# Histogram of special edges taken chunk by chunk, with experts set between its chunks

## What was changed

The work of a round is cut into its eight chunks. For a chunk, `pull` finds the eights of four segments, `strike` removes them, `digits` splits the 32 values, and `low_hot` and `high_hot` make the one-hots. In the fixed rounds `pull` of the next chunk is issued ahead of the one-hots of the present one, and its `strike` and `digits` behind them. The key now carries the destination plus 128 rather than plus 1; the high digit comes from a scaling and a rounding in float, and the low digit from one multiply-add, four instructions a chunk on 32 columns where there were five a round on 256. The high digit is then one larger, so its one-hot is compared with the values 1 to 64. On TensorE and ScalarE, two quarters of experts stand ahead of the first chunk and one behind each of the 48 fixed chunks; none stand ahead of the loop. That is 50 quarters in this stretch where there were 42; the eight come from those that ran behind the lists' ranks. The loop's rounds run the same helpers chunk by chunk.

```diff
--- before.py
+++ after.py
@@ -675,7 +675,7 @@
 PRE_PAIRS = PAIRS // 2
 LOOPED = PAIRS - PRE_PAIRS - DIRECT
 PRE_NODES = (0, 0, 0, 1, 1, 1, 1, 1, 1, 1, 1, 1, 1, 2, 2, 2)
-PRE_ROUND = 6
+PRE_HEAD = 2
 PRE_LISTS = 27
 PRE_UNIT = 14
 IN_SCAN = 60
@@ -1155,20 +1155,20 @@
                 pre(PRE_NODES[b])
                 heads(b)
 
-            def histogram(s_at):
+            def histogram(s_at, beside=0):
                 for q in range(RC // HIST):
                     pe.wait_ge(s_one, s_at(q))
                     for j in range(HIST):
                         ins = pe.matmul(hist, one_lo[:, q % 2, :, j], one_hi[:, q % 2, :, j], start=False, stop=False,
                                         skip_group_check=True)
                     ins.then_inc(s_hist, 1)
+                    pre(beside)
 
             pe.wait_ge(s_hsb, NBLK)
             pe.matmul(hist, zero[:, :], zero[:, 0:NT], start=True, stop=False, skip_group_check=True)
+            pre(PRE_HEAD)
             for r in range(ROUNDS0):
-                pre(PRE_ROUND)
-                histogram(lambda q: r * (RC // HIST) + q + 1)
-            pre(PRE_ROUND)
+                histogram(lambda q: r * (RC // HIST) + q + 1, 1)
             pe.wait_ge(s_round, 1)
             n = pe.value_load(n_round[0:1, 0:1], min_val=1, max_val=SEG // 8)
             with pe.Fori(0, n) as i:
@@ -1308,8 +1308,7 @@
                         act.wait_ge(s_tT[k], 16)
                         load_tokens(k)
                 pre(PRE_NODES[b])
-            for r in range(ROUNDS0 + 1):
-                pre(PRE_ROUND)
+            pre(PRE_HEAD + ROUNDS0 * (RC // HIST))
             pre(PRE_LISTS)
             pre(UNITS0)
             pre(PRE_UNIT + 6)
@@ -1409,7 +1408,7 @@
                 dve.scalar_tensor_tensor(code[:, cols], ia[:, :], CODE_BASE, ib[:, :], ALU.bitwise_or, ALU.bitwise_or)
                 then(dve.scalar_tensor_tensor(fb[:, :], ia[:, :], float(M - 1), fa[:, :], ALU.is_equal, ALU.mult))
                 then(dve.tensor_tensor(fa[:, :], fa[:, :], fb[:, :], ALU.subtract))
-                dve.scalar_tensor_tensor(key[:, cols], dst[:, s, :], 1.0, fb[:, :], ALU.add, ALU.mult)
+                dve.scalar_tensor_tensor(key[:, cols], dst[:, s, :], float(P), fb[:, :], ALU.add, ALU.mult)
                 then(dve.tensor_scalar(ic[:, :], fa[:, :], -1.0, None, ALU.mult))
                 dve.tensor_reduce(lsegs[:, c * (ECH // LSEG):(c + 1) * (ECH // LSEG)],
                                   fa[:, :].rearrange("p (s w) -> p s w", w=LSEG), AX.X, ALU.add)
@@ -1444,36 +1443,67 @@
             then(dve.tensor_reduce(tot[:, 1:2], segs[:, :], AX.X, ALU.max))
             dve.nop().then_inc(s_tot, 1)
 
-            def round_of_eights(hist_at):
-                for q in range(EC // SEG):
+            EIGHTS = HIST // 8
+
+            def pull(c):
+                for q in range(EIGHTS * c, EIGHTS * c + EIGHTS):
                     ins = dve.max(cand[:, 8 * q:8 * q + 8], key[:, SEG * q:SEG * q + SEG])
-                then(ins)
-                for q in range(EC // SEG):
+                return ins
+
+            def strike(c):
+                for q in range(EIGHTS * c, EIGHTS * c + EIGHTS):
                     part_of = key[:, SEG * q:SEG * q + SEG]
                     ins = dve.match_replace(part_of, cand[:, 8 * q:8 * q + 8], part_of, 0.0)
-                then(ins)
-                then(dve.tensor_scalar(ia[:, 0:RC], cand[:, :], -1.0, None, ALU.add))
-                then(dve.tensor_scalar(ib[:, 0:RC], ia[:, 0:RC], P - 1, None, ALU.bitwise_and))
-                dve.tensor_copy(lo[:, :], ib[:, 0:RC])
-                then(dve.tensor_scalar(ic[:, 0:RC], ia[:, 0:RC], 7, None, ALU.arith_shift_right))
-                then(dve.tensor_copy(hi[:, :], ic[:, 0:RC]))
-                for q in range(RC // HIST):
-                    hist_at(q)
-                    cols = slice(HIST * q, HIST * q + HIST)
-                    dve.tensor_tensor(one_lo[:, q % 2, :, :], iota3[:, :, :],
-                                      lo[:, cols].unsqueeze(1).to_broadcast([P, P, HIST]), ALU.is_equal)
-                    dve.tensor_tensor(one_hi[:, q % 2, :, :], iota3[:, 0:NT, :],
-                                      hi[:, cols].unsqueeze(1).to_broadcast([P, NT, HIST]), ALU.is_equal).then_inc(s_one, 1)
+                return ins
+
+            def digits(c):
+                cols = slice(HIST * c, HIST * c + HIST)
+                then(dve.tensor_scalar(fa[:, cols], cand[:, cols], -(P - 1) / 2, 1.0 / P, ALU.add, ALU.mult))
+                then(dve.tensor_scalar(fa[:, cols], fa[:, cols], ROUND, ROUND, ALU.add, ALU.subtract))
+                dve.tensor_copy(hi[:, cols], fa[:, cols])
+                then(dve.scalar_tensor_tensor(lo[:, cols], fa[:, cols], -float(P), cand[:, cols], ALU.mult, ALU.add))
+
+            def low_hot(c):
+                cols = slice(HIST * c, HIST * c + HIST)
+                return dve.tensor_tensor(one_lo[:, c % 2, :, :], iota3[:, :, :],
+                                         lo[:, cols].unsqueeze(1).to_broadcast([P, P, HIST]), ALU.is_equal)
+
+            def high_hot(c):
+                cols = slice(HIST * c, HIST * c + HIST)
+                return dve.tensor_tensor(one_hi[:, c % 2, :, :], iota3[:, 1:NT + 1, :],
+                                         hi[:, cols].unsqueeze(1).to_broadcast([P, NT, HIST]), ALU.is_equal)
+
+            def round_of_eights(hist_at):
+                for c in range(RC // HIST):
+                    then(pull(c))
+                    then(strike(c))
+                    digits(c)
+                    hist_at(c)
+                    low_hot(c)
+                    high_hot(c).then_inc(s_one, 1)
 
             EACH = RC // HIST
             for k in range(2):
                 dve.wait_ge(s_tT[k], 16 * (NBLK // 2))
             dve.wait_ge(s_iota, 16)
-            for r in range(ROUNDS0):
-                def before(q):
-                    if r * EACH + q >= 2:
-                        dve.wait_ge(s_hist, r * EACH + q - 1)
-                round_of_eights(before)
+            then(pull(0))
+            then(strike(0))
+            digits(0)
+            for z in range(ROUNDS0 * EACH):
+                if z >= 2:
+                    dve.wait_ge(s_hist, z - 1)
+                c, ahead = z % EACH, (z + 1) % EACH
+                more_rounds = z + 1 < ROUNDS0 * EACH
+                if more_rounds:
+                    pulled = pull(ahead)
+                    pulled.then_inc(s_vec, 1)
+                    steps[0] += 1
+                low_hot(c)
+                high_hot(c).then_inc(s_one, 1)
+                if more_rounds:
+                    dve.wait_ge(s_vec, steps[0])
+                    then(strike(ahead))
+                    digits(ahead)
             dve.wait_ge(s_top, 1)
             then(dve.tensor_scalar(ia[:, 0:1], top2[:, 1:2], 7.0 - 8.0 * ROUNDS0, 8.0, ALU.add, ALU.max))
             then(dve.tensor_scalar(n_round[:, 0:1], ia[:, 0:1], 3, None, ALU.logical_shift_right))
```

## What the kernel has to compute

```python
def _forward(x, edge_index, W_gat, att_src, att_dst, b_gat, ln_gamma, ln_beta, W1, b1, W2, b2):
    M = Bc * Nc                                   # 8192 tokens here (8 x 32 x 32), D = 256
    x_flat = x.reshape(M, Dc)
    h = (x_flat @ W_gat).reshape(M, HEADS, NUM_EXPERTS)
    loops = jnp.arange(M, dtype=edge_index.dtype)
    src = jnp.concatenate([edge_index[0], loops])  # 1,048,576 edges, endpoints in 0..65535
    dst = jnp.concatenate([edge_index[1], loops])
    e = jax.nn.leaky_relu(a_src[src] + a_dst[dst], negative_slope=0.2)
    e_max = jax.ops.segment_max(e, dst, num_segments=M)
    ee = jnp.exp(e - e_max[dst])
    denom = jax.ops.segment_sum(ee, dst, num_segments=M)
    alpha = ee / (denom[dst] + 1e-16)
    agg = jax.ops.segment_sum(h[src] * alpha[:, :, None], dst, num_segments=M)...
    scores = _layernorm(agg, ln_gamma, ln_beta).reshape(M, HEADS, NUM_EXPERTS).mean(1)
    topk_s, topk_i = jax.lax.top_k(scores, TOP_K)
    w = jax.nn.softmax(topk_s, axis=-1)
    for ei in range(NUM_EXPERTS):                 # 4 experts, each on every token
        g = jnp.where(topk_i == ei, w, 0.0).sum(-1)
        hh = jax.nn.gelu(x @ W1[ei] + b1[ei], approximate=False)
        out = out + g[..., None] * (hh @ W2[ei] + b2[ei])
    return out
```

## Where the time went without the edit

| | |
|---|---|
| time, median of 3 | 4730.82 us (4730.08 to 4730.88) |
| the profiled execution's own time | 4733.05 us |
| its span in the profile | 4731.2 us |
| TensorE busy | 4165.0 us (88%) |
| VectorE busy | 3212.1 us (68%) |
| ScalarE busy | 1321.1 us (28%) |
| TensorE idle until the high one-hots were made, both layers | 20.2 us, 4 times, longest 9.9 |
| VectorE idle before low one-hots, until the histogram freed a buffer | 57.5 us, 84 times |
| VectorE idle until ScalarE's exponential in the edge window, first layer | 22.3 us, once |
| TensorE idle before up products, until the GELU | 38.7 us, 6 times |

### One profiled run, no edit

How to read it: one execution, slowest core, us unless ns; L and a number is a source line. 1 busy time by engine, 2 the same in 40 slices (tenths; PEclk the granted TensorE clock), 3 DMA queues, 4 the chain that set the end, 5 groups by cost and what they waited for, 6 DMA issues and landing times. The chain is left out here.

```text
span 4731.2 us, 58554 instructions
## 1 busy us (share of the span) xinstructions
PE 4165.0 (88%) x20740; PEld 2396.8 (51%) x20740; DVE 3212.1 (68%) x6178; ACT 1321.1 (28%) x1761; POOL 1114.3 (24%) x1132
## 2 busy tenths in 40 slices
PE   5999999999848999989999883856899998999976
PEld 2333333333235788645555542644687755555544
DVE  3676666766587999974743177869799887490246
ACT  2555555555423011102222210213211111223221
POOL 1111111111100000047673400000000017675610
PEclk9999999999858677899999996867777799999988
DMA  3000000000043001111333375225100011234348
GB/s 126 10 28 28 19 10 28 28 19 10 32 157 128 28 28 36 54 28 55 87 71 85 109 261 174 81 97 168 60 31 33 28 63 37 65 80 77 87 153 296
DMA packets 270884, 354.07 MB, mean 75 GB/s; under 512 B 35210, under 2 KB 233226, under 8 KB 269328
## 3 DMA queue, kind: packets, MB, share of 16 engines
q1 hardware_dynamic: 153936, 178.05, 11.2%
q10 hardware_dynamic: 83904, 148.92, 9.5%
q0 software_dynamic: 32768, 23.36, 3.4%
HBM read 234.87 MB, written 115.35 MB: 74 GB/s over the span
## 5 line engine op out<-in xcount | busy, mean ns | idle before, releaser
L1100 PE MATMUL l_pu<-l_tt,l_w 128*128 128x512 f32 x2048 | 1032.9, 630 | 66.7 <-ACT l_hid L1255 38.7
L1113 PE MATMUL l_pd<-l_w,l_hid 128*128 128x256 f32 x4096 | 1032.5, 395 | 0.0
L1255 ACT ACTIVATE l_hid<-l_pu,l_b 128x512 f32<-128x512 f32 x512 | 351.2, 687 | 1799.2 <-PE l_pu L1100 1796.8
L1113 PEld LDWEIGHTS l_pd<-l_w,l_hid 128*128 128x128 f32 x4096 | 743.7, 191 | 145.0 <-issue 3.4
L370 DVE TENSOR_TENSOR at_pr<-at_ps,at_decay 128x1024 f32<-128x1024 f32 x512 | 604.0, 1217 | 196.0 <-PE at_ps L491 194.9
L298 ACT ACTIVATE at_ab<-at_pr 128x1024 f32<-128x1024 f32 x512 | 537.2, 1055 | 524.0 <-DVE at_pr L370 501.3
L1100 PEld LDWEIGHTS l_pu<-l_tt,l_w 128*128 128x128 f32 x2048 | 411.0, 204 | 377.8 <-issue 351.1
L1162 PE MATMUL l_ph<-l_one_hi,l_one_lo 128*128 128x64 bf16 x3584 | 442.6, 302 | 20.2 <-DVE l_one_hi L1465 20.2
L1162 PEld LDWEIGHTS l_ph<-l_one_hi,l_one_lo 128*128 128x128 bf16 x3584 | 440.4, 148 | 22.8 <-DVE l_one_hi L1465 21.8
L1047 POOL DMA_INDIRECT l_g<-hs_rows,l_i_src x336 | 317.2, 944 | 144.0 <-issue 101.8
L491 PE MATMUL at_ps<-at_qr,at_kr 32*128 32x512 f32 x2048 | 318.5, 642 | 23.2 <-DVE at_pr L370 11.8
(11 more groups left out here) (326 smaller groups left out, 4624.1 us busy)
## 6 DMA issues: line engine op xcount, KB each, us to landing
l_tt<-tT ACTq DMA_DIRECT2D x132, 512.0 KB, 3.2
ys<-l_yst ACTq DMA_DIRECT2D x112, 512.0 KB, 3.0
l_yb<-ys SPq DMA_DIRECT2D x112, 512.0 KB, 8.7
at_xt<-in_x SPq DMA_DIRECT2D x16, 1024.0 KB, 5.3
l_xt<-x SPq DMA_DIRECT2D x32, 512.0 KB, 4.0
tT<-l_xnT ACTq DMA_DIRECT2D x32, 512.0 KB, 4.2
l_xo<-x SPq DMA_DIRECT2D x32, 512.0 KB, 4.9
x<-at_xt SPq DMA_DIRECT2D x8, 1024.0 KB, 4.3
```

The costliest lines, as they stand in the source:

```text
L1100: ins = pe.matmul(ps_u[q % 2][:, :], w1[:, (k // 16) % 2, c, P * q:P * q + P], tt[:, s, c, :], start=(c == 0), stop=(c == KK - 1))
L1113: ins = pe.matmul(out, hid[:, k % 2, c, P * r:P * r + P], w2[:, q % 2, c, :], start=False, stop=(c == MB - 1), skip_group_check=True)
L1255: act.activation(hid[:, k % 2, q, :], ps_u[q % 2][:, :], ACT.Gelu, bias=b1[:, k // 16, q:q + 1]).then_inc(s_act, 1)
```

## Measured

The edit cost 2.6% of the run time.

The kernel takes 4851.95 us after the change (median of 8, 4849.27 to 4853.62), against 4730.78 us before: a ratio of 1.0256, 95% interval 1.0245 to 1.0267. That is 121 us more, nearly twice the 64 us that were forecast, and 12 us above the range.

The account below looks back on a forecast made before the run. TensorE was taken to bound the kernel where the change acts. Terms per layer summed as -4 + 16 + 9 + 23 = +44 us, but +32 was taken as likeliest: 4795 us in all, range 4735 to 4840.

Parts of the forecast that it names:

- The direction, and what bounds the stretch: Fixed rounds: TensorE sets the pace at 7.8 us a chunk and quarter, VectorE near 7.2; chance of slower 0.76.
- The start: Before each layer's first chunk: it is ready about 20 us earlier, and the 9.9 us idle shrinks by some 4 us.
- The clock: Fixed rounds: some 40% of 48 short histogram stretches drop the clock, 1.7 us each, +23 us net a layer.
- The way named to end faster: Clock never falls in the mixed stretch (-10 us a layer), seventh round's idle covered: about 4715 us; chance of faster 0.16.
- The data-dependent round: Seventh round, its six covering quarters lost: TensorE idles about 3.2 us a chunk from the third on, +16 us a layer.
- The exponential: After the list work: ScalarE reaches its exponential 31 us earlier relative to VectorE, waits 9 us, TensorE behind it: +9 us a layer.

## Review

### Why the change cost 121 us, and where the prediction was wrong

The main cause is TensorE's clock in the mixed stretch. Each time the granted clock falls to 0.50 (1.2 GHz) during or just after histogram, the next four up products take 2.9 to 3.7 us in place of 1.9. Before the change this happened six times a layer in the fixed rounds, once a round. With a quarter behind each of 48 chunks of 3.93 us it happens at 26 of them. A chunk with its quarter takes 8.68 us where 7.78 us (3.93 + 3.85) is the cost at the full clock: 43 us a layer, against the 11 us that the slow restarts cost before (rounds of 56.5 us where the work is 31.5 us of histogram and 23.1 us of experts). That is 32 us a layer net, 64 us in all. With the same work cut finer, half a quarter behind each half chunk, the clock was 1.00 for all of the 365 us and 300 us looked at in the two layers, and the kernel took 4771.25 us in place of 4851.95 us. With two quarters behind every second chunk, all 24 returns to experts a layer were slow, nearly as many as the 26, and the kernel took 4841.56 us, nearly as long. What makes the clock fall is shown only so far: the stretches of experts were always cut or joined together with those of histogram.

The other terms, per layer: 15.8 us of idle in the data-dependent round, 15 us at the exponential, and 4 us gained at the start. The sum is 32 + 15.8 + 15 - 4 = 59 us, or 118 us in two layers, against 121 us measured.

Point by point:

- **The direction, and what bounds the stretch: right.** TensorE sets the pace in the fixed rounds, and VectorE, at 7.09 us a chunk (7.2 were estimated), waits for it, 132.6 us in both layers. Its fewer digit instructions earn nothing there.
- **The start: right.** The idle before the first chunk fell from 9.9 to 5.8 us (from 8.3 to 4.0 us in the second layer), where 4 us less were forecast.
- **The clock: the mechanism was right, the term mis-sized.** It was put at 23 us net a layer, from a clock that falls at 40% of the 48 chunks and costs 1.7 us each time; it measured 32 us. The price was right: each slow start costs 1.6 us by the chunk distances (9.40 against 7.79 us). The count was not: 26 of the 48 chunks in each layer, 54%, are followed by a slow quarter. The forecast then took 32 us a layer in place of its own sum of 44 us, because this term "may be smaller". No row supported that discount, and it alone cost 24 us of the 57 us of error. The way named to end faster, a clock that never falls in the mixed stretch, did not come; its own terms (10 and 4 us gained a layer, 9 lost, the idle of the data-dependent round covered) give 4721 us, not the 4715 that were stated.
- **The data-dependent round: the size was right (16 us, measured 15.8), the reason only in part.** It rightly set VectorE's 7.2 us a chunk against TensorE's 3.96, but took it that the six quarters which this round has lost would have covered the difference. With six quarters put back ahead of it the five gaps of about 3.2 us stayed; with VectorE's work there also done a whole round at a time they were gone, and the kernel took 4836.75 us, 29 us less than with the quarters alone (4866.17 us). VectorE makes a chunk in 7.1 to 7.3 us and may be only two chunks ahead, because there are two one-hot buffers; no work put in front of the round changes this.
- **The exponential: the mechanism was right, the term too small.** It was put at 9 us, which is 31 us of moved quarters less the 22.3 us that VectorE had waited for ScalarE. That wait held 2.6 us in which ScalarE loaded its table and computed the exponential (1.28 + 1.32 us), so only 19.7 us of it were slack; VectorE's result that ScalarE needs also came 2.7 us later (588.0 us behind the end of the histogram in place of 585.3 us), and TensorE restarted at the low clock after its 13.4 us of idle, 1.9 us more. Together that is 15 us in the first layer. With the exponential of the edge window and the ranks for the next one put later by the same eight quarters, the kernel took 4816.60 us, 35 us less.

With half quarters and these later positions together the kernel took 4740.61 us, 8.8 us above the kernel before as it ran beside it (4731.85 us). The stretch from its first quarter to the end of the data-dependent round tells where these are: it takes 439.4 and 439.2 us in the two layers, against 404.6 and 403.8 us before and 30.8 us for the quarters that moved in, which is 8.6 us more. TensorE's idle time before histogram is 24 us more there (44.2 against 20.2 us, both layers); the difference, some 15 us, is what the slow restarts that are gone gave back.

Of the clock, the Trainium skill says the same on its page "TensorE: Matmul & The Clock Gate", section "What's actually happening": a gate lets through half or all of the pulses according to how busy the array has lately been, so that there are two levels, 1.2 and 2.4 GHz. The windows here show just these two (0.50 and 1.00) wherever they don't straddle a change. The same page, "HAM oscillation — how this bites in real kernels", tells of a loop in which idle waits bring the clock down in every turn. In this kernel the fall needs no idle time: TensorE's records are busy for 410.0 of 410.0 us of the mixed stretch (1540 to 1950 us of the span), and the clock falls in it at about every second chunk. Here the measurement decides.

### What to carry to other kernels

Where dense products are interleaved with light ones, look at the granted clock in windows of 1 to 2 us at the seam, not at its mean: the mean rose from 0.72 to 0.85 here while the stretch grew by 43 us beyond the work moved into it. The price is the number of falls times the slow restart, so interleave either much finer than the shortest stretch that brings a fall (1.97 us brought none here, 3.93 us one at 26 of 48) or coarsely (rounds of 31.5 us paid for one fall each, 11 us a layer). And when work is moved from one place in a queue to another, every position counted in that work, on other engines too, moves with it: take the slack of the wait there, less the waiting engine's own time, before moving it.

### What the runs showed of the hardware beyond what was expected

The histogram's products do not depend on the clock: a chunk of 32 products took 3.97 us at 0.50 and 3.92 us at 1.00, about 123 ns a product, where four dense up products take 3.69 us at the low clock and 1.88 at the full one. The low one-hots are read as weights, and the high ones as what streams past them, with 64 bytes between neighbouring elements (`[:, q % 2, :, j]` of a tile whose innermost dimension is 32 in bf16). The Trainium skill, "SBUF — State Buffer", in the part on SBUF cachelines in the section "Door 1: The DMA port swizzle", says that each access that crosses to a new line of 16 bytes pays a penalty. That would fit a cost that isn't the array's; no run here changed the step, so it remains argued.

The falls lock into a rhythm. With stretches of histogram of 3.93 us between quarters of 3.85 us, about every second one is followed by a slow quarter, 26 of 48 in each layer. The slow up products grow from about 3.0 us to about 3.6 us from one slow turn to the next, then two slow turns follow each other, and the growth starts anew. With stretches of 7.9 us all 24 returns of each layer are slow; with stretches of 1.97 us the clock is 1.00 for all of the 365 and 300 us looked at.
